# First layer of the NOT branch computed with the sample rows stationary, begun on half rows

**Trace summary.** How to read it: one execution, slowest core, us unless ns; L and a number is a source line. 1 busy time by engine, 2 the same in 40 slices (tenths; PEclk the granted TensorE clock), 3 DMA queues, 4 the chain that set the end, 5 groups by cost and what they waited for, 6 DMA issues and landing times.

```text
span 169.1 us, 2345 instructions; the slowest of 8 cores (168.2 to 169.1 us)
## 1 busy us (share of the span) xinstructions
PE 162.8 (96%) x866; PEld 138.7 (82%) x866; DVE 120.1 (71%) x159; ACT 97.7 (58%) x117; POOL 25.9 (15%) x21
## 2 busy tenths in 40 slices
PE   6996999999999999999999999999999999999983
PEld 5776999998888888888888888888788888888982
DVE  4373668783587865956668999459985699999721
ACT  3251847818645646546566978448452597778430
POOL 2500277000404022033033060000000000000000
PEclk9999999999999999999999999999999999999999
DMA  4989999999999998863566999999998568992000
GB/s 32 317 181 281 329 301 312 353 321 319 352 317 286 314 309 271 212 224 124 167 204 142 259 311 291 327 347 297 355 389 327 195 222 272 322 318 104 2 4 0
DMA packets 13010, 42.31 MB, mean 250 GB/s; under 512 B 2607, under 2 KB 2735, under 8 KB 12998
## 3 DMA queue, kind: packets, MB, share of 16 engines
q1 hardware_dynamic: 10694, 37.96, 68.7%
q0 software_dynamic: 2304, 4.20, 11.0%
HBM read 46.34 MB, written 0.00 MB: 274 GB/s over the span
## 4 chain that ended last, share of the span: by engine, by line
PE 90%; DMA 6%; issue 1%; DVE 1%; POOL 1%; ACT 0%; POOLq 0%; DVEq 0%
PE acc_ps L481 23%; PE acc_ps L483 23%; PE acc_ps L482 23%; PE fill_ps L361 6%; DMA rows<-tables,lists 4%; PE acc_ps L399 4%; PE acc_ps L397 4%; PE acc_ps L398 4%; DMA num_sb<-numbers 1%; PE acc_ps L367 1%; POOL rows L312 1%; PE acc_ps L475 1%; PE acc_ps L394 0%; PE acc_ps L415 0%; PE acc_ps L395 0%
## 5 line engine op out<-in xcount | busy, mean ns | idle before, releaser
L675 DVE TENSOR_TENSOR wsp<-wraw,wsp 128x1024 fp32r<-128x1024 f32 x69 | 82.9, 1223 | 26.3 <-ACT wsp L499 20.6
L499 ACT ACTIVATE wsp<-wraw 128x1024 fp32r<-128x1024 f32 x69 | 72.2, 1058 | 36.5 <-PE acc_ps L483 22.7
L481 PE MATMUL acc_ps<-wsp,X 128*128 128x512 f32 (+1 forms) x178 | 69.3, 390 | 0.0
L483 PE MATMUL acc_ps<-wsp,X 128*128 128x512 f32 (+1 forms) x178 | 67.7, 380 | 0.0
L482 PE MATMUL acc_ps<-wsp,X 128*128 128x512 f32 (+1 forms) x178 | 67.5, 379 | 0.0
L483 PEld LDWEIGHTS acc_ps<-wsp,X 128*128 128x128 f32 x178 | 33.5, 188 | 6.5
L482 PEld LDWEIGHTS acc_ps<-wsp,X 128*128 128x128 f32 x178 | 33.6, 189 | 5.9
L481 PEld LDWEIGHTS acc_ps<-wsp,X 128*128 128x128 f32 x178 | 33.5, 188 | 5.8
L312 POOL DMA_INDIRECT rem<-tables,lists x8 | 14.9, 1862 | 55.8 <-DMA rem<-tables,lists 40.9
L514 ACT ACTIVATE X<-fill_ps 128x512 fp32r<-128x512 f32 (+1 forms) x22 | 12.4, 568 | 16.6 <-PE fill_ps L361 16.6
L692 DVE TENSOR_TENSOR X<-fill_ps,X 128x512 fp32r<-128x512 f32 (+1 forms) x19 | 12.5, 660 | 7.6 <-ACT X L514 7.4
(11 more groups left out here) (77 smaller groups left out, 63.3 us busy)
## 6 DMA issues: line engine op xcount, KB each, us to landing
wraw<-units SPq DMA_DIRECT2D x69, 512.0 KB, 6.7
late<-late_bias SPq DMA_DIRECT2D x1, 640.0 KB, 8.7
and_bias<-and_bias_row SPq DMA_DIRECT2D x1, 512.0 KB, 8.3
pair<-dense SPq DMA_DIRECT2D x1, 324.0 KB
staged<-bias_rows SPq DMA_DIRECT2D x1, 141.1 KB
rows<-tables,lists POOLq DMA_INDIRECT x8, 11.5
rem<-tables,lists POOLq DMA_INDIRECT x8, 7.1
ident<-ident_in SPq DMA_DIRECT2D x1, 68.0 KB
```

What stands on the lines that cost most here:

```text
L481: pe.matmul(ps, xhi, whi, start=not begun[r], stop=False)
L483: mm = pe.matmul(ps, xhi, wlo, start=False, stop=end)
L499: act.activation(wsp[:, u % SPLIT, 0, :], wraw[:, u % RAW, :], ACT.Copy).then_inc(w_hi, 1)
L675: dve.tensor_tensor(wsp[:, u % SPLIT, 1, :], wraw[:, u % RAW, :], wsp[:, u % SPLIT, 0, :].bitcast(f32), ALU.subtract).then_inc(w_split, 1)
```

**Starting point.**

- median of 3 runs (lowest, highest): 171.5 us (170.88, 172.77)
- the profiled execution's own time: 171.03 us
- its span in the trace, slowest core (all cores): 169.1 us (168.2 to 169.1)
- TensorE matmul busy: 162.8 us, 96%
- VectorE, ScalarE, GpSimd busy: 120.1, 97.7, 25.9 us
- chain that ended last: PE 90%, DMA 6%, issue 1%, DVE 1%, POOL 1%
- granted TensorE clock: 0.997 to 1.0 on all cores
- DMA: 42.31 MB, mean 250 GB/s

**Reference program.**

```python
e = stack([tbl_f[ids[:, f]] for f in range(8)], axis=1)          # (1024, 8, 1024)
t = tanh(relu(e[:, [2, 3]] @ Wn1 + bn1) @ Wn2 + bn2)             # stages n1, n2
iv = e.at[:, [2, 3], :].set(t)
def pair_fuse(pairs, W1, b1, W2, b2):
    v = concatenate([iv[:, pairs[:, 0]], iv[:, pairs[:, 1]]], axis=-1)
    return relu(v @ W1 + b1) @ W2 + b2
and_out = pair_fuse([[0, 1], [2, 3]], Wa1, ba1, Wa2, ba2)        # a1, and a part of z
or_out = pair_fuse([[4, 5]], Wo1, bo1, Wo2, bo2)                 # o1, and a part of z
z = (and_out.sum(1) + or_out.sum(1) + fields in no pair) / count
h = relu(concatenate([z, dense_ctx], 1) @ W_top1 + b_top1)       # t1
y = relu(h @ W_top2 + b_top2) @ W_top3                           # t2, last layer
```

**Patch.** Stage n1 loses its turned form. It now has the form of the other stages, with rows stationary and 512 columns of weights moving; VectorE adds its bias, which a new transfer of 512 KB spreads over all partitions, and four fills transpose its result for n2. The first rows are gathered in halves of 2 KB, first the first half of both NOT slots, then the second half. Stage n1 begins with slot 0 of units 0 and 1, then takes slot 1 of both, then units 2 and 3 with both slots. The products on zeros are 27 before the first fill and 3 behind the first two. The bias rows for n2 and z are loaded behind unit 7 and split after unit 5 (before: unit 1). The slot numbers are read into VectorE's registers after part 0 of unit 0 (before: after unit 7). The pair rows are gathered after the high part of unit 7 (before: unit 2), and the remaining fields in the order 4, 5, 6, 7, 0, 1, 2, 3. Three later items of VectorE's or TensorE's order move by two or three units.

```diff
-EARLY = {(0, 3): 2, (1, 1): 3}
+EARLY = {(0, 0): 2, (0, 1): 3}
-TURNED = ("n1",)
-BIAS_AT = 1
+BIAS_AT = 5
+FIRST_SUMS_AT = AT["n1", 1] + 1
-WARM_UPS, MORE_WARM_UPS = 31, 4
+WARM_UPS, MORE_WARM_UPS = 27, 3
+ROWS_FIRST = [(0, (0,)), (1, (0,)), (0, (1,)), (1, (1,)), (2, (0, 1)), (3, (0, 1))]
 FILLS = (
-    [Fill(-1, -1, "row", 0, 0), Fill(-1, -1, "row", 0, FB), Fill(-1, -1, "row", 1, 0, blocks=2)]
-    + [Fill(0, 0, "row", 1, 2, blocks=2), Fill(0, 2, "row", 1, FB)]
+    [Fill(-1, -1, "row", 0, 0, blocks=2), Fill(-1, -1, "row", 0, 2, blocks=2)]
+    + [Fill(0, 0, "row", 1, 0), Fill(0, 1, "row", 0, FB), Fill(1, 1, "row", 1, FB)]
+    + [from_stage("relu", AT["n1", 1] + 2, 1, X_HID[0], 0, "n1", 0), from_stage("relu", AT["n1", 1] + 3, 0, X_HID[1], 0, "n1", 1)]
+    + [from_stage("relu", AT["n2", 0], 0, X_HID[0], 1, "n1", 0), from_stage("relu", AT["n2", 0], 1, X_HID[1], 1, "n1", 1)]
...
-       Fill(AT["a1", 1] + 3, 0, "sum", X_AND, 0), Fill(AT["z", 0] + 2, 0, "sum", X_AND, FB),
+       Fill(AT["a1", 1] + 6, 0, "sum", X_AND, 0), Fill(AT["z", 0] + 2, 0, "sum", X_AND, FB),
-NOTS_LEFT_AT = AT["a1", 1] + 1
+NOTS_LEFT_AT = AT["a1", 1] + 3
+REST_ORDER = [(f + F // 2) % F for f in range(F)]
-PAIRS_FROM = 2
+PAIRS_FROM = 7
-SOURCES_AT = AT["n1", 1] + 3
+SOURCES_AT = 0
...
 def splits_after(unit):
-    n1_end = AT["n2", 0] - 1
-    first = {0: [], 1: list(range(4, SPLIT + 2)), n1_end - 1: [], n1_end: [n1_end + SPLIT - 1, n1_end + SPLIT]}
+    first = {0: [], 1: list(range(4, SPLIT + 2))}
 def low_splits_after(unit):
-    later = {o1_end - 1: [], o1_end: [o1_end + SPLIT - 1, o1_end + SPLIT],
+    later = {n1_end: [], n1_end + 1: [n1_end + SPLIT, n1_end + 1 + SPLIT],
+             o1_end - 1: [], o1_end: [o1_end + SPLIT - 1, o1_end + SPLIT],
...
# sync
-            sp.wait_ge(row_in[0], 16)
+            sp.wait_ge(half_in[0][0], 16)
             for u in range(2, RAW):
                 load(u)
-                if u == 3:
-                    sp.dma_start(bias_raw, bias_rows).then_inc(bias_in, 16)
+            sp.dma_start(late[:, 0:H], first_bias.to_broadcast([P, H])).then_inc(first_bias_in, 16)
+            sp.dma_start(bias_raw, bias_rows).then_inc(bias_in, 16)
# gpsimd
-            pool.wait_ge(lists_ready, 1)
-            for s in range(NOTS):
-                gather(rows[:, s, :], tables, L_NOT + s, row_in[s])
+            half_rows = tables.rearrange("r (h c) -> (r h) c", h=2)
+            for c in range(2):
+                pool.wait_ge(lists_ready, c + 1)
+                for s in range(NOTS):
+                    gather(rows[:, s, c * COLS:(c + 1) * COLS], half_rows, L_NOT + c * NOTS + s, half_in[c][s])
# tensor
-            def turned_products(i, j, unit):
...
+            def open_sum(ps, unit):
+                slot = unit.slots[0]
+                pe.wait_ge(fill_hi, 1)
                 for d in range(unit.chunks):
+                    for part in range(2):
+                        pe.matmul(ps, X[:, slot, unit.k0 + d, 0, :], wsp[:, 0, part, d * COLS:(d + 1) * COLS],
+                                  start=d == 0 and part == 0, stop=False)
+                pe.wait_ge(fill_lo, 1)
+                for d in range(unit.chunks):
+                    pe.matmul(ps, X[:, slot, unit.k0 + d, 1, :], wsp[:, 0, 0, d * COLS:(d + 1) * COLS],
+                              start=False, stop=False)
             for n, f in fills_at(-1):
-                if f.slot == 1:
-                    warm_up(fill_ps[3], MORE_WARM_UPS)
                 fill(n, f)
+            warm_up(fill_ps[3], MORE_WARM_UPS)
...
+                order = ROWS_FIRST if i == 0 else [(j, range(len(x.slots))) for j, x in enumerate(stage_units)]
+                for j, sums in order:
# scalar: read_turned is gone; vector: split_turned is gone
+                if u == FIRST_SUMS_AT:
+                    for r in range(NOTS):
+                        read_result(AT["n1", 1] - 1, 0, r)
                 for i, r in WHOLE.get(u, ()):
-                    if STAGES[i][0] in ("a1", "o1", "z"):
+                    if i and STAGES[i][0] in ("n1", "a1", "o1", "z"):
                         read_result(u, i, r)
```

More of the change, by code:

```diff
@@ L22 @@
 SLOTS = NOTS + 2 * ANDS + 2 * ORS
-L_NOT, L_PAIR, L_REST, L_FROM = 0, NOTS, SLOTS, SLOTS + F
+L_NOT, L_PAIR, L_REST, L_FROM = 0, 2 * NOTS, NOTS + SLOTS, NOTS + SLOTS + F
 LISTS = L_FROM + SLOTS
@@ L148, in low_splits_after @@
     o1_end, z_end = AT["a1", 1] - 1, AT["t1", 0] - 1
-    later = {o1_end - 1: [], o1_end: [o1_end + SPLIT - 1, o1_end + SPLIT],
+    n1_end = AT["n2", 0] - 1
+    later = {n1_end: [], n1_end + 1: [n1_end + SPLIT, n1_end + 1 + SPLIT],
+             o1_end - 1: [], o1_end: [o1_end + SPLIT - 1, o1_end + SPLIT],
              z_end - 1: [], z_end: [UNITS - 2], z_end + 1: [UNITS - 1]}
@@ L165, in read_by_act, with tower @@
 def read_by_act(stage):
-    return STAGES[stage][0] in TURNED + ("n2", "t1")
+    return STAGES[stage][0] in ("n2", "t1")
 def read_count(stage, result):
     return sum(SUMS[i] for i in range(stage) if read_by_act(i) == read_by_act(stage)) + result + 1
[L175 to L182, removed]
+def tower(nc, tables, units, bias_rows, first_bias, and_bias_row, late_bias, dense, numbers, ident_in, y_dram):
     f32, f32r, i32 = mybir.dt.float32, mybir.dt.float32r, mybir.dt.int32
@@ L203, in tower @@
         dense_sp = sb("dense_sp", [DSTACK, DCOLS], f32r)
-        ident = sb("ident", [P, P + len(TURNED) * KC])
+        ident = sb("ident", [P, P])
         num_sb = sb("num_sb", [P, NUMBERS], i32)
@@ L221, in tower @@
         y_rows = sb("y_rows", [P, Y_TILE])
-        bias_raw = staged[0:BSTACK, :, :].rearrange("p a b -> p (a b)")[:, 0:COLS + BIASES]
+        bias_raw = pair[0:BSTACK, :, :].rearrange("p a b -> p (a b)")[:, 0:COLS + BIASES]
         zeros = X[:, X_WARM, :, :, :].rearrange("p a b c -> p (a b c)")
@@ L234, in tower @@
         bias_in, late_in, dense_in = sem("bias_in"), sem("late_in"), sem("dense_in")
+        first_bias_in = sem("first_bias_in")
         raw_in = [sem(f"raw_in{s}") for s in range(RAW)]
@@ L241, in tower @@
         cleared = sem("cleared")
-        row_in = [sem(f"row_in{s}") for s in range(SLOTS)]
+        half_in = [[sem(f"half_in{c}{s}") for s in range(NOTS)] for c in range(2)]
+        row_in = {s: sem(f"row_in{s}") for s in range(NOTS, SLOTS)}
         rem_in, rem_steps = sem("rem_in"), sem("rem_steps")
@@ L249, in tower @@
         and_bias_in, and_relu = sem("and_bias_in"), sem("and_relu")
-        turned_hi, turned_lo = sem("turned_hi"), sem("turned_lo")
         y_cleared, y_ready, y_turned, y_out = sem("y_cleared"), sem("y_ready"), sem("y_turned"), sem("y_out")
@@ L258, in wait_read @@
             engine.wait_ge(act_read if read_by_act(i) else dve_read, read_count(i, r))
[L260 to L266, removed]
         def staged_for(engine, i, r):
@@ L285, in _ @@
             load(1)
-            sp.wait_ge(row_in[0], 16)
+            sp.wait_ge(half_in[0][0], 16)
             for u in range(2, RAW):
                 load(u)
-                if u == 3:
-                    sp.dma_start(bias_raw, bias_rows).then_inc(bias_in, 16)
+            sp.dma_start(late[:, 0:H], first_bias.to_broadcast([P, H])).then_inc(first_bias_in, 16)
+            sp.dma_start(bias_raw, bias_rows).then_inc(bias_in, 16)
             for u in range(RAW, UNITS):
                 if u == LATE_AT:
+                    sp.wait_ge(dve_read, 2 * NOTS)
                     sp.dma_start(late[:, :], late_bias.to_broadcast([P, LATE_COLS])).then_inc(late_in, 16)
@@ L298, in _ @@
                 if u == DENSE_IN_AT:
+                    sp.wait_ge(bias_split, 1)
                     sp.dma_start(dense_raw, dense).then_inc(dense_in, 16)
@@ L317, in _ @@
             pool.memset(rem[:, :], 0.0).then_inc(cleared, 1)
-            pool.wait_ge(lists_ready, 1)
-            for s in range(NOTS):
-                gather(rows[:, s, :], tables, L_NOT + s, row_in[s])
-            pool.wait_ge(lists_ready, 2)
+            half_rows = tables.rearrange("r (h c) -> (r h) c", h=2)
[3 more added lines that the diff above has]
+                    gather(rows[:, s, c * COLS:(c + 1) * COLS], half_rows, L_NOT + c * NOTS + s, half_in[c][s])
+            pool.wait_ge(lists_ready, 3)
             pool.wait_ge(w_hi, PAIRS_FROM + 1)
@@ L326, in _ @@
                 gather(rows[:, s, :], tables, L_PAIR + s - NOTS, row_in[s])
-            pool.wait_ge(lists_ready, 3)
+            pool.wait_ge(lists_ready, 4)
             pool.wait_ge(w_hi, UNPAIRED_FROM + 1)
             pool.wait_ge(cleared, 1)
-            for f in range(F):
-                if f:
-                    pool.wait_ge(rem_in, 16 * f)
+            for step, f in enumerate(REST_ORDER):
+                if step:
+                    pool.wait_ge(rem_in, 16 * step)
                 gather(rem[:, :], tables, L_REST + f, rem_in, ALU.add)
@@ L346, in fill @@
                 if f.kind == "row":
-                    pe.wait_ge(row_in[f.slot], 16)
```

(61 more changed lines are left out.)

**After the run.** The edit cost 2.4% of the run time.

| | before | after |
|---|---|---|
| median | 171.19 us (10 runs, 170.73 to 172.77) | 175.35 us (10 runs, 174.71 to 176.14) |
| ratio | | 1.0239, 95% interval 1.0204 to 1.0275 |
| profiled execution, its own time | 171.03 us | 175.55 us |
| spans by core | 168.2 to 169.1 us | 172.5, 169.4, 169.8, 173.7, 171.3, 170.4, 169.7, 173.8 us |
| granted clock, cores 3 and 7 | 1.0, 0.997 | 0.989, 0.990 |

The kernel became slower by 2.4%, where 169.5 us were forecast. The spread over the cores is new: 0.9 us before, 4.4 us after. Cores 3 and 7, the slowest, have a lower mean clock.

The account below looks back on a forecast made before the run. TensorE, 96% busy, was taken to bound the kernel. Start, products and fills, 10.9 + 22.1 + 3.2, ended n1 at 36.2 us against 38.2, 2.0 us less, hence 169.5 us (range 168.0 to 171.8).

Parts of the forecast that it names:

- That nothing later makes TensorE wait, and that the bias has slack: After n1: its gain keeps full size to the end if TensorE never waits later; pair rows, registers and bias have slack.
- the later gather of the pair rows has slack and should not move the end: Pair rows, gathered later than before: expected to have slack and leave the kernel's end where it was.
- The start of n1 at 10.9 us, 3.6 us earlier: Head: half a row by 9.7 us, then fills (0.5 us) and zero products (0.7 us); n1 started at 14.46 us before.
- The terms for products and fills: Stage n1 on TensorE: 96 products 0.23 us apart, 22.1 us; seven four-block fills at 0.46 us, 3.2 us in all.
- some of the gain may go to waits for the other halves of the rows: Early n1: other row halves share the DMA engines with units 2 to 7, possibly costing some gain; no size given.
- The path to the slower side: Head: four gathers of about 3 us each, last half near 18 us, 4 us wait, 173.5 us; slower by over 1%: 0.12.

Follow-up runs that it names:

- the repeated run: The changed kernel, nothing edited, run again beside the kernel before on a chip with the full clock: 175.46 us against 171.25 us, ratio 1.026 (1.023 to 1.029).

**Why the prediction was wrong.**

The forecast was 169.5 us, 2.0 us less; the measured change is 171.19 to 175.35 us, ratio 1.0239 (1.0204 to 1.0275).

**The main cause.** The new form of n1 needs its bias spread over all partitions, a transfer of 512 KB, and it stands in the queue ahead of weight unit 8 at a time when the DMA engines are full. At the 300 GB/s of that stretch it is worth an estimated 1.7 us of transfer time. Unit 8 came as late as 31.4 us on the slowest core. VectorE reads n1's first sums behind its work on units 8 and 9, so TensorE stood idle for 2.7 us, and then ran about 3.4 us at half the clock, another 1.7 us. In two runs on chips with the full clock, ScalarE took up unit 8 at 27.8 to 31.7 us with the transfer and at 26.1 to 28.9 us without it. With the transfer alone left out (zeros in its place, so n1 lacks its bias) the kernel stood at 1.0072 of the kernel before (1.0046 to 1.0098), where the unedited change stood at 1.026 (1.023 to 1.029). With the register loads gone and the sums read ahead of the splits, the same 512 KB made 3.9 us of difference: 175.34 against 171.47 us. Part of these 3.9 us is not unit 8 but the bias itself, for which the earlier read had to wait. The delay reaches the end undiminished, since TensorE has no slack behind n1: 5.0 us at the second half of n2, 5.0 us at the end of core 7.

**That nothing later makes TensorE wait, and that the bias has slack.** This is the step that failed: the forecast put the wait behind the new transfer at nothing. I had taken the sums of products and fills on TensorE, and had looked at the order of the transfers for the half rows only. The share of the DMA engines in the kernel before (core 4) was 0.93 to 1.03 in every stretch of 6 us from 12 to 36 us. A new 512 KB there had to delay everything behind it. In the kernel before, the sums of n1 went through ScalarE ahead of its unit 8, and nothing urgent stood behind a late unit.

**That the later gather of the pair rows has slack and should not move the end.** Wrong too, though nothing was lost by it: with the pair rows gathered early again, the kernel was far worse, 1.0426 of the kernel before (1.0301 to 1.0552), on a chip where leaving out the bias transfer stood at 1.0015. The later gather made room that the change needs.

**The start of n1 at 10.9 us, 3.6 us earlier.** The time was nearly right: 11.27 us on core 7, 10.5 to 11.9 us over the cores. The gain was not: the forecast read the old start, 14.46 us, from core 4, the latest of eight cores that began at 13.6 to 14.5 us. Core by core the start moved by 1.9 to 3.5 us.

**The terms for products and fills.** Each was right: the products started 0.23 us apart and a fill of four blocks took 0.44 us. Set in a row they fell a little short. With constants for the register loads and the sums read first, one core waited only 0.3 us in n1, and n1 took 25.1 us from its first product to the start of n2, where the two terms give 24.3 us. This core began n2 1.3 us earlier than in the kernel before, had 0.9 us of fills in n2 to follow, and ended 0.4 us earlier. So even there most of the 2.0 us did not come. With the register loads and the bias transfer taken out and the sums read first, so that only waits for unit 2 or a half row were left, n2 began within 1 us of when it began before on seven of the eight cores.

**That some of the gain may go to waits for the other halves of the rows.** The right place, but too small and mostly named for the wrong thing. The wait before unit 2, with two short ones around it, took 1.9 us on core 7, about the whole forecast gain. I first blamed the six register loads, which held VectorE from 14.6 to 17.9 us. With constants in their place and the sums read first the wait stayed (0.3 to 2.5 us at the full clock), and ScalarE took up unit 2 at 14.0 to 17.5 us. Two more kernels had the register loads, the late read of the sums and the bias transfer all taken out. With unit 2 loaded ahead of the half rows the wait was down to 0.3 us, but n1 started at 12.4 us or later, ratio 1.0048 (1.0015 to 1.0082); with unit 2 loaded behind the first half row the ratio was 1.0028 (0.9999 to 1.0057). n1 can start earlier, but the bytes that it needs next did not come earlier.

**The path to the slower side** that I had named, a last half row near 18 us and 4 us of waiting for it, gave 173.5 us. The time lay beyond that too, and for another reason; a wait for the rows was at most 1.8 us in any profiled run with unit 2 loaded behind them.

What the order of VectorE's work is worth differed between the chips. At a clock that fell to 0.8125 in two stretches, the kernel that reads the sums first stood at 1.0024 (0.9992 to 1.0056) of the kernel before. At the full clock, with the register loads gone too, it stood at 1.0255 (1.0228 to 1.0282), no better than the unedited 1.026; on its slowest core VectorE then waited 2.9 us for the bias itself, and TensorE 2.2 us for the next thing behind the late units. The unedited change was not run on the chip with the lower clock, and reading the sums first was not run alone at the full clock, so how much of that difference is the chip and how much the pair of edits stays open.

Sums of n1 that were whole by about 26 us were read at 35.95 us, behind the low parts of two units that came late. The Trainium skill, "TensorE: Matmul & The Clock Gate", Part 1, section "Architectural detail: the array is 16× 32×32, not 1× 128×128", calls ScalarE and VectorE strictly first in, first out, and this trace agrees.

**What to carry to other kernels.**

Where the DMA engines are full, add up the bytes that must have landed by each point, the new ones with them, before trusting a sum of TensorE's work; an earlier start is worth nothing past the point where the bytes run out. On an engine that works in order, ask for each urgent small piece which late transfer stands ahead of it, and expect a change of order to move the wait to the next piece unless the bytes go. A wait of over 2 us on TensorE may cost almost as much again in clock (here 1.7 us behind a wait of 2.7 us), and with eight cores the unluckiest one sets the time.

**What the runs showed of the hardware.**

- On the chips with the full clock, long waits of TensorE were mostly followed by 3.4 us (core 5 of the repeated run: 6.8 us) at 0.50 of the clock: those of 2.2, 2.4, 2.5, 2.7, 2.8 and 3.5 us. One of 2.3 us was not. Near 2.0 us it went either way: one of 2.03 us was, one of 1.99 and one of 2.05 us were not. Two waits of 1.3 and 1.8 us close together were followed by it too. So cores that do the same work ended at 170.0 to 175.0 us in one execution.
- The DMA engines of a core moved 253 to 345 GB/s in stretches of 6 us at a busy share of 0.94 to 1.04. The Trainium skill, "DMA: Bandwidth & Descriptors", section Bandwidth, gives about 358 GB/s as the limit of the HBM for each core with both cores of a domain at work; the stretches of 6 us measured here stay below it, but shorter ones do not, and there the measurement decides: 369 GB/s over 2 us on core 5 of the repeated run of the change, and 406 GB/s in one slice of 4.3 us on core 7 of its first profile.
- In one of four comparisons the chip granted 0.8125 of the clock in stretches of 22 to 46 us in all on every core of the four profiles, and the kernel before took 176.89 us there against 171.2 to 171.8 us in the others. The Trainium skill, "TensorE: Matmul & The Clock Gate", Part 1, tells of a limiter at 13/16 once three cores of a die run dense matmuls. Here eight cores ran them every time, and in three of the four comparisons no such stretch was seen, so the trace does not bear this out on every chip.
